# Carried state of a chunked retention: product and sum of 128x256 on GpSimd instead of two fused operations on VectorE

## What was changed

Both carries of a chunk are made on GpSimd as two instructions over 128x256, a product with the decay broadcast along the last axis and then a sum in place, with a semaphore between them. They stand in GpSimd's order after the statistics of the norm `n3` and after `pool_drive` of pair 4. The two carries are gone from VectorE, and in VectorE's order the third scan of a step stands ahead of the fifth up product of `f1`, not behind it.

```diff
--- before.py
+++ after.py
@@ -273,8 +273,8 @@
         k_turned, k_rounded, k_parted = sem("k_turned"), sem("k_rounded"), sem("k_parted")
         kv_made, k_decayed, v_copied = sem("kv_made"), sem("k_decayed"), sem("v_copied")
         g_made, g_tanh, g_gated = sem("g_made"), sem("g_tanh"), sem("g_gated")
-        outer_made, outer_masked, state_ready, states_read = (
-            sem("outer_made"), sem("outer_masked"), sem("state_ready"), sem("states_read"))
+        outer_made, outer_masked, state_decayed, state_ready, states_read = (
+            sem("outer_made"), sem("outer_masked"), sem("state_decayed"), sem("state_ready"), sem("states_read"))
         scores_made, probs_made, probs_used = sem("scores_made"), sem("probs_made"), sem("probs_used")
         ret_squared, ret_var, ret_log, ret_root = sem("ret_squared"), sem("ret_var"), sem("ret_log"), sem("ret_root")
         g_scaled, ret_gated = sem("g_scaled"), sem("ret_gated")
@@ -828,21 +828,6 @@
                                     ALU.mult).then_inc(outer_masked, 1)
 
         @per_chunk
-        def dve_carry(dve, c, t):
-
-            dve.wait_ge(outer_masked, c + 1)
-            if t == TT - 1:
-                dve.wait_ge(states_read, c + 1)
-                dve.wait_ge(state_ready, TT * c + t)
-            else:
-                after(dve, state_ready, TT * c)
-            for f in range(FT):
-                last = nc.vector.scalar_tensor_tensor(retain[:, (t + 1) % TT, f, :], retain[:, t, f, :],
-                                                      const("chunkdecay")[:, f:f + 1], kvmask[:, t, f, :],
-                                                      ALU.mult, ALU.add)
-            last.then_inc(state_ready, 1)
-
-        @per_chunk
         def dve_score(dve, c, u):
             f, rg = u // 4, u % 4
             dve.wait_ge(scores_made, 4 * c + u // 2 + 1)
@@ -956,6 +941,22 @@
             for k in range(n.vars):
                 nc.gpsimd.tensor_tensor(n.shift[:, k * TT:(k + 1) * TT], n.minus[:], n.rstd[:, k * TT:(k + 1) * TT],
                                         ALU.mult).then_inc(n.done["shift"], 1)
+
+        @per_chunk
+        def pool_carry(pool, c, t):
+
+            pool.wait_ge(outer_masked, c + 1)
+            if t == TT - 1:
+                pool.wait_ge(states_read, c + 1)
+                pool.wait_ge(state_ready, TT * c + t)
+            else:
+                after(pool, state_ready, TT * c)
+            g = TT * c + t
+            new = retain[:, (t + 1) % TT]
+            nc.gpsimd.tensor_tensor(new, retain[:, t], const("chunkdecay").unsqueeze(2).to_broadcast([P, FT, P]),
+                                    ALU.mult).then_inc(state_decayed, 1)
+            pool.wait_ge(state_decayed, g + 1)
+            nc.gpsimd.tensor_tensor(new, new, kvmask[:, t], ALU.add).then_inc(state_ready, 1)
 
         @per_chunk
         def pool_norm_split(pool, c, n):
@@ -1220,8 +1221,8 @@
             dve_keys_values(dve, i - 2, 0)
             dve_gate(dve, i - 3, f1, 4)
             dve_norm_split(dve, i - 5, n5)
+            dve_scan(dve, i - 4, 2)
             dve_up(dve, i - 3, f1, 4)
-            dve_scan(dve, i - 4, 2)
             dve_gate(dve, i - 3, f1, 5)
             dve_up(dve, i - 3, f1, 5)
             dve_scan(dve, i - 4, 3)
@@ -1238,7 +1239,6 @@
             dve_outer(dve, i - 2)
             dve_gate(dve, i - 5, f3, 2)
             dve_up(dve, i - 5, f3, 2)
-            dve_carry(dve, i - 2, 0)
             dve_gate(dve, i - 5, f3, 3)
             dve_scan(dve, i - 4, 6)
             dve_up(dve, i - 5, f3, 3)
@@ -1302,7 +1302,6 @@
             dve_state_inputs(dve, i - 3)
             if i == 2:
                 dve_wide(dve, 1)
-            dve_carry(dve, i - 2, 1)
             dve_steps_size(dve, i - 3)
             dve_gate(dve, i - 2, f1, 0)
             dve_up(dve, i - 2, f1, 0)
@@ -1337,10 +1336,12 @@
             pool_collect(pool, i - 2, 1)
             pool_drive(pool, i - 2, 3)
             pool_norm_stats(pool, i - 1, n3)
+            pool_carry(pool, i, 0)
             pool_collect(pool, i - 2, 2)
             if i == 0:
                 pool_down(pool)
             pool_drive(pool, i - 2, 4)
+            pool_carry(pool, i, 1)
             pool_collect(pool, i - 2, 3)
 
         def sp_step(sp, i):
```

## The program it belongs to

```python
def _L0_attn_a_ref(x, ...):
    h = _layernorm(x, norm1_w, norm1_b)
    q = split(h @ wq)
    k = split(h @ wk) * DH ** (-0.5)
    v = split(h @ wv)
    Dm = _decay_mask(S, NHEAD, x.dtype)      # gamma_h ** (s - t) for s >= t
    scores = jnp.einsum('bhsd,bhtd->bhst', q, k) * Dm[None]
    ret = jnp.einsum('bhst,bhtd->bhsd', scores, v)
    ...
x = x + _L0_attn_a_ref(_layernorm(x), ...)
x = x + _L0_ffn_ref(_layernorm(x), ...)
x = x + _L0_attn_b_ref(_layernorm(x), ...)   # selective scan
x = x + _L0_ffn_ref(_layernorm(x), ...)
```

## Where the time went without the edit

| | |
|---|---|
| median of 3 runs | 704.22 us (704.14 to 708.88) |
| profiled execution | 706.26 us, span 703.8 us |
| granted TensorE clock, mean | 0.922 |
| busy: PE / DVE / ACT / POOL | 584.3 / 533.6 / 378.2 / 411.1 us |
| share of the chain that ended last | PE 61%, DVE 13%, ACT 8%, POOL 8%, issue 5% |

### Profiler output for the unedited kernel

The page is one execution under the profiler, slowest core; times in us unless marked ns, Lnnn a source line. Parts: engine busy times, 40 slices in busy tenths (PEclk is TensorE's granted clock), DMA queues, the critical chain, the costliest instruction groups (busy, mean ns, idle before and its releaser), DMA issues.

```text
span 703.8 us, 11941 instructions
## 1 busy us (share of the span) xinstructions
PE 584.3 (83%) x4384; PEld 525.3 (75%) x4384; DVE 533.6 (76%) x1065; ACT 378.2 (54%) x747; POOL 411.1 (58%) x358
## 2 busy tenths in 40 slices
PE   0474799796989997999799989998999888945637
PEld 0453789696969986998699879987998786944526
DVE  3664665389869996999699969996899679856733
ACT  3422524564567546864776468546854665445411
POOL 0300201366767776777677767776777569848940
PEclk9975799797999999999999999999999999986958
DMA  8600000041003211421132112211320132212300
GB/s 315 216 1 0 1 1 1 13 128 72 31 5 116 65 58 34 107 76 53 40 97 86 44 48 93 90 32 45 94 89 32 47 93 89 76 55 97 83 22 15
DMA packets 26923, 46.83 MB, mean 67 GB/s; under 512 B 2800, under 2 KB 9456, under 8 KB 26736
## 3 DMA queue, kind: packets, MB, share of 16 engines
q1 hardware_dynamic: 26864, 46.05, 20.3%
HBM read 43.68 MB, written 2.36 MB: 65 GB/s over the span
## 4 chain that ended last, share of the span: by engine, by line
PE 61%; DVE 13%; ACT 8%; POOL 8%; issue 5%; DMA 3%; SPq 2%; POOLq 0%; DVEq 0%; ACTq 0%
PE bank L302 30%; PE bank L354 14%; PE bank L506 5%; PE bank L417 4%; POOL hbuf L990 3%; PE bank L444 3%; POOL hbuf L978 3%; DVE n_stats L716 2%; DVE hbuf L922 2%; PE bank L320 2%; DMA dn_int<-w_dn_dram 2%; ACT gated L744 2%; SPq L1003 2%; ACT bank L646 1%; POOL n_rstd L951 1%
## 5 line engine op out<-in xcount | busy, mean ns | idle before, releaser
L922 DVE TENSOR_TENSOR_SCAN hbuf<-bank,hstate,hbuf 128x256 f32<-128x256 f32 x256 | 177.5, 734 | 42.2 <-ACT bank L646 41.0
L978 POOL TENSOR_TENSOR hbuf<-du,b_rep 128x1024 f32<-128x1024 f32 x64 | 151.8, 2378 | 46.1 <-PE bank L506 40.5
L646 ACT ACTIVATE bank<-delta,a_neg 128x256 f32<-128x256 f32 x256 | 111.6, 469 | 87.8 <-DVE hbuf L922 87.8
L990 POOL TENSOR_TENSOR hbuf<-hbuf,c_rep 128x1024 f32<-128x1024 f32 x64 | 152.1, 2377 | 5.2
L302 PE MATMUL bank<-in_f_hi,gu_hi 128*128 128x256 f32 x384 | 108.5, 310 | 6.4 <-DVE hid L774 4.8
L951 POOL TENSOR_TENSOR n_rstd<-n_var,cst 128x2 f32<-128x2 f32 (+1 forms) x40 | 31.1, 778 | 129.5 <-DVE n_var L721 91.2
L302 PE MATMUL bank<-in_f_lo,gu_hi 128*128 128x256 f32 x384 | 98.7, 285 | 0.0
L354 PE MATMUL bank<-dn_int,hid 128*128 128x256 f32 x384 | 89.6, 381 | 0.7 <-issue 0.7
L506 PE MATMUL bank<-cst,hbuf 128*128 128x128 f32 x512 | 75.5, 297 | 10.9 <-POOL hbuf L990 10.9
L564 ACT ACTIVATE hid<-bank,gate_half 128x256 f32<-128x256 f32 x96 | 45.2, 471 | 73.1 <-PE bank L302 71.3
L302 PEld LDWEIGHTS bank<-in_f_hi,gu_hi 128*128 128x128 f32 x384 | 74.2, 193 | 13.7 <-DVE hid L774 7.2
(11 more groups left out here) (155 smaller groups left out, 1305.8 us busy)
## 6 DMA issues: line engine op xcount, KB each, us to landing
c_rep<-bc_dram SPq DMA_DIRECT2D x64, 256.0 KB, 3.6
b_rep<-bc_dram SPq DMA_DIRECT2D x64, 256.0 KB, 3.4
xr<-x_dram SPq DMA_DIRECT2D x8, 256.0 KB, 5.8
out_dram<-xr SPq DMA_DIRECT2D x8, 256.0 KB, 2.2
raw_w<-w_dram SPq DMA_DIRECT2D x2, 768.0 KB, 11.9
raw_gu<-w_gu_dram SPq DMA_DIRECT2D x2, 768.0 KB, 12.8
raw_qkvg<-w_qkvg_dram SPq DMA_DIRECT2D x2, 512.0 KB, 7.7
cst<-consts_dram SPq DMA_DIRECT2D x1, 1024.0 KB, 10.1
```

The costliest lines, as they stand in the source:

```text
L646: nc.scalar.activation(banks[6][:, ft * T:(ft + 1) * T], delta[:, c % 2, ft, :], ACT.Exp, scale=a_neg[:, k:k + 1]).then_inc(decay_made, 1)
L922: nc.vector.tensor_tensor_scan(h, banks[6][:, ft * T:(ft + 1) * T], h, hstate[:, n, ft:ft + 1], ALU.mult, ALU.add).then_inc(scanned, 1)
L978: nc.gpsimd.tensor_tensor(hbuf[:, g % 3], du[:].unsqueeze(1).to_broadcast([P, 2, FT, T]), b_rep[:, g % RING].unsqueeze(2).to_broadcast([P, ...
L990: nc.gpsimd.tensor_tensor(h, h, c_rep[:, g % RING].unsqueeze(2).to_broadcast([P, 2, FT, T]), ALU.mult).then_inc(outs_made, 1)
```

## Measured

Faster: a run takes 0.61% less time than it did.

| | before | after |
|---|---|---|
| median of 7 runs | 705.71 us (703.26 to 708.88) | 700.93 us (699.83 to 702.69) |
| ratio | | 0.9939, 95% interval 0.9916 to 0.9961 |
| profiled execution: time, span | 706.26 us, 703.8 us | 700.93 us, 699.1 us |
| DVE busy | 533.6 us | 505.3 us |
| POOL busy | 411.1 us | 430.0 us |

What follows compares the result with a forecast made beforehand. TensorE, 83% busy, was taken to set the pace in the steady part. VectorE -1 to -3 us, GpSimd slips 0 to +3 and start 0 to +2 were summed to about -0.2, so 704.0 us, range 699 to 709.

Steps and rivals of the forecast that it cites:

- the three terms: Whole kernel: VectorE -1 to -3 us, GpSimd slips 0 to +3, start 0 to +2, summed to about -0.2.
- GpSimd's cost and the steady part: GpSimd, each chunk: 1.5 us per carry; slips of 1.5 then 2.3 us mostly swallowed by idle time, costing 0 to 0.4.
- VectorE's relief: VectorE, each chunk: two carries leave, about 1.2 us per chunk, 10 us in all, off the path; term -1 to -3.
- The start: Chunks 0 and 1: longer carry costs about 0.9 us each, removed 2.43 us carry may return some; term 0 to +2.
- The moved scan: Ahead of the up product: delays it from 370.4 to about 371.8 us, could lose a few tenths in some chunks.

Runs made afterwards that it cites:

- the first four experiments: Changed kernel with down product early again, 704.08 us; kernel before with that product held, 702.22, with third chunk's first carry on GpSimd, 699.51, with both, 695.54.

## Afterwards

### Why the prediction was right in its range and wrong in its reasons

The time, 700.9 us, lies in the range of 699 to 709, and within 1% of before as forecast. The sum said -0.2 us; measured were -4.8 in the medians. (The midpoints of the three terms, -2, +1.5 and +1 us, add up to +0.5 and not to -0.2.) That the range held is luck as far as the gain goes, for its main cause stands in no term of the sum. This cause is in the start: a VectorE subtraction of 128x1536 for the weights had been blocked by a GpSimd product of 128x1536 (5.04 us against 1.75 alone). The change happens to hold that product back. Undoing this alone cost 3.2 of the 4.8 us. Two smaller effects come on top. A VectorE carry that was blocked in the same way in the third chunk is gone, and the moved scan acts both ways, shorter in the third chunk and longer in the tail.

**GpSimd's cost and the steady part: right.** The forecast put a carry on GpSimd at 1.5 us and its slip of about 2 us per chunk into idle time before the norm handover. A carry took 0.61 + 0.73 us, and the four chunks of the steady part took 284.7 us before and 284.7 after. Nothing was gained there by VectorE's relief either: in these four chunks each second carry took 3.5 us before, and TensorE never waited for it.

**VectorE's relief: mis-sized.** The forecast had 1.2 us per chunk leave VectorE, 10 us in all, from the median of 347 ns of a carry instruction, and had it land off the path because TensorE rarely waits for VectorE. The 32 instructions took 29.8 us, a mean of 971 ns. The maximum of 2427 ns that stood beside the median was taken for one slow carry of the first chunks; in fact 7 of the 16 pairs were slow, and the first of them ran at 166.97 us, in the third chunk, where TensorE did wait for it. The timeline of GpSimd before explains their length:

```profile
166.09 2.37 POOL L990 TENSOR_TENSOR hbuf<-hbuf,c_rep 128x1024 f32<-128x1024 f32 x1
168.42 2.40 POOL L978 TENSOR_TENSOR hbuf<-du,b_rep 128x1024 f32<-128x1024 f32 x1
175.41 0.19 POOL L987 COPY hstate<-hbuf 128x4 f32<-128x4 f32 x1 [4.59 <-DVE hbuf L922]
```

The pair of carries began at 166.97 and ended at 170.96. Its first instruction ended at 168.61, 0.15 us after GpSimd's at 168.46; the second ended 0.14 us after GpSimd's at 170.82. In the start, the subtraction began at 29.34, GpSimd's product ended at 32.77, and 32.77 - 29.34 + 1.75 = 5.18 us, where 5.04 was measured. The Trainium skill, page "SBUF — State Buffer", says in the section "Who interferes with whom" that a VectorE instruction with two SBUF inputs contends with a GpSimd instruction that reads SBUF, and in its summary of rules for kernel authors that the second one to issue is blocked until the first finishes. The trace agrees: the carry and the subtraction read two SBUF operands and took 3.99 and 5.04 us beside GpSimd against 0.61 and 1.75 alone, while the mask product just ahead of the slow carry, which has one operand in PSUM, took its usual 0.68 us at 166.26 beside the same GpSimd instruction.

**The start: wrong sign.** The forecast had chunks 0 and 1 lose up to 2 us to the longer carry. TensorE waited 0.49 us for it in the first chunk, in place of a wait of 0.39 us before, and not at all in the second. The forecast did not see that the first carry, which waits for the first chunk, holds back everything behind it on GpSimd, among it the 3.45 us product of the down weights, whose result TensorE wants only at 115 us. So VectorE's subtraction ran unblocked, a wait of 1.74 us of TensorE for the VectorE work behind it was gone, and the first `kvmask` (the masked product of a chunk, whose starts mark the stages here) came at 38.7 instead of 42.7 us. With that product alone put early again the kernel took 704.08 us, 3.2 more than the changed one; with all carries left on VectorE and only the product held back it took 702.22, 3.4 less than before. Part of the 4.0 us is the clock: before, TensorE had 0.67 of full clock from 36 to 40 us, after it had 1.00; with only one later carry moved, so with the subtraction still blocked, but the clock at 1.00, the first `kvmask` came at 40.5.

**The third chunk: missed.** Between the third and the fourth `kvmask` the changed kernel is 3.8 us faster. TensorE had waited 1.52 us for the slow carry and 1.26 us for the probabilities behind it, and both waits are gone. But the changed kernel with the moved scan put back took 70.9 us there, against 72.7 before and 68.9 with the move. So about 2 of the 3.8 us come with the moved scan and 1.8 without it. The granted clock of 4 us windows shows the two parts, before:

```profile
166.00:170.00 4.00, 3.10 (x20) 0.63 0.29 106
170.00:174.00 4.00, 1.72 (x8) 0.50 0.34 124
174.00:178.00 4.00, 4.00 (x28) 0.59 0.03 11
```

after, 4 us earlier as the start is:

```profile
162.00:166.00 4.00, 3.69 (x24) 0.60 0.34 106
166.00:170.00 4.00, 4.00 (x38) 0.98 0.02 4
170.00:174.00 4.00, 3.79 (x60) 1.00 0.34 131
```

and after with the scan put back, where the slow carry is gone all the same:

```profile
161.00:165.00 4.00, 3.98 (x23) 0.50 0.27 100
165.00:169.00 4.00, 4.00 (x24) 0.50 0.03 7
169.00:173.00 4.00, 4.00 (x36) 0.76 0.39 132
```

Without the slow carry TensorE worked through (4.00 us busy where it had 1.72), but at its lower level (0.50 of full, 1.2 GHz). The early return to full clock came only together with the moved scan. Why the move did this is not shown.

With only that one carry moved to GpSimd the kernel took 699.51 us, 6.1 less than before. Of this 4.2 us lie ahead of the carry in its trace and 1.6 us in its stage. With the down weights' product held in both kernels, moving that carry gave 6.7 us (702.22 to 695.54), of which 3.2 lie ahead and 3.5 in the stage. So the carry is worth 1.6 to 3.5 us by the stages. All four executions of each of these two kernels were faster than every execution of the kernel that they are compared with here, so the pieces ahead are hardly the chance of one execution; why they come is not known.

**The moved scan: mis-placed.** The forecast gave it a few tenths in some chunks, from an up product that would be ready just before TensorE wants its bank. In the steady part nothing clear was lost (284.2 to 284.7 us with the move, 284.2 to 284.7 without). In the tail TensorE waited 0.67 us for exactly that product at 576 us in the changed kernel; the three kernels with the moved scan take 180.7 to 181.4 us from the last `kvmask` to the last store at a granted clock of 0.86, the five without it 177.6 to 179.2 at 0.87 to 0.88. Against that stand the 2 us that it gives between the third and the fourth `kvmask`. In whole times it cost 3.4 us in one pair of kernels (698.93 against 695.54) and 1.8 in another (700.93 against 699.16), the second within its uncertainty. But the scan first runs between the second and the third `kvmask`, and in the traces of these pairs 1.7 and 0.7 us of the difference lie ahead of the second; the stages behind it leave 1.8 and 1.1 us for the move.

**What stays open.** With both blocked instructions taken out and 15 carries left on VectorE the kernel took 695.54 us, 5.4 less than the changed one. In the traces 2.9 us of this lie between the first and the second `kvmask`, where TensorE did the same 296 records and waited the same 17 us in all, at a granted clock of 0.79 against 0.71. This does not need the carries on GpSimd: the kernel with all carries on VectorE and only the product held back took 58.4 us there at 0.71 as well, like the changed one with 58.7. What makes the clock rise earlier in one kernel than in another there was not settled.

### What to carry to other kernels

Read the mean and the maximum of a group of instructions beside its median: an instruction that is blocked by another engine shows as a long instruction, not as idle time, and 7 slow ones of 16 pairs are invisible in the median. When work moves to another engine's queue, look at what stands behind it there and now starts later; here that mattered more than the work itself. Before moving work off a loaded engine, look whether TensorE waits for that engine in the stage: about 4 us per chunk off VectorE were worth nothing in the steady part, while one blocked pair in the third chunk had made TensorE wait 2.8 us. And when two kernels differ in a stage where they run the same instructions, look at the granted clock: here the same matmuls with the same waits took 55.8 us in one kernel and 58.4 in another.

### What the hardware showed

- Blocking between VectorE and GpSimd goes both ways: a carry's product on GpSimd took 2.16 us at 44.24 us, beside VectorE's 128x1536 subtraction of 2.10 us from 43.83 on, against 0.61 alone.
- Two VectorE instructions in a row were blocked by one GpSimd instruction each (3.99 us for 0.61), so a pair does not run through once it is let in.
- Removing waits of TensorE did not by itself bring its clock back sooner: in the third chunk the kernel before, with 2.8 us of waits, was granted 0.63, 0.50 and 0.59 in three windows of 4 us, and the changed kernel with its scan put back, without these waits, 0.50, 0.50 and 0.76.
- The 19 executions of the kernel before that were measured beside the first four experiments spread by 5.5 us (702.62 to 708.10), with a mean granted clock of 0.924 in the fastest and 0.915 in the slowest. With identical instructions the first `kvmask` came at 42.7 us in one trace, with the clock at 0.67 from 36 to 40 us, and at 40.5 us in another where it stayed at 1.00.
